# The scan's gradient is handed to TensorE whole, and TensorE's groups of a chunk stand in another order

### What is the reference?

```python
def _ln_l2_bwd(Z, tgt, g, b):
    D = Z.shape[-1]
    mu = Z.mean(-1, keepdims=True)
    var = ((Z - mu) ** 2).mean(-1, keepdims=True)
    std = jnp.sqrt(var + EPS_IN)
    xh = (Z - mu) / std
    gxh = (g * xh + b - tgt) * g
    return (D * gxh - gxh.sum(-1, keepdims=True) - xh * (gxh * xh).sum(-1, keepdims=True)) / (D * std)
...
def step(carry, inp):
    W1c, b1c = carry
    xq, xk, xv, et = inp
    Z1 = xk @ W1c + b1c
    grad = _ln_l2_bwd(Z1, xv - xk, g, bb)
    Attn1 = jnp.tril(xq @ xk.swapaxes(-1, -2))
    b1_bar = b1c - jnp.tril(et) @ grad
    Z1_bar = xq @ W1c - et * Attn1 @ grad + b1_bar
    last_eta = et[..., -1, :, None]
    W1n = W1c - (last_eta * xk).swapaxes(-1, -2) @ grad
    b1n = b1c - (last_eta * grad).sum(-2, keepdims=True)
    return ((W1n, b1n), xq + _ln(Z1_bar, g, bb, EPS_IN))
```

### What was edited?

DVE no longer forms a tail. It computes y first, then the statistics, a centred yc and a centred zc; ACT scales m by rq into `mq`; the gradient is zc times e, less mq, and PE gets it in one group for z. Centring now goes through SCALAR_TENSOR_TENSOR, and the factor HD is in g2. POOL writes two kinds of masked pairs, not three. PE's list of a chunk becomes: z, causal pairs, bias, half an output bias (chunks 0, 1, 4, 5), mean sum, state update, queries, products, keys.

```diff
-        mask = sb("pair_mask", [P, 3, PW])
+        mask = sb("pair_mask", [P, 2, PW])
...
-        pair = sb("pairs", [P, 2, CH, 3, PW])
-        pair_q = sb("pairs_scaled", [P, 2, PW])
+        pair = sb("pairs", [P, 2, CH, 2, PW])
         zb = sb("zbar", [P, 2, CH, HD])
         st = sb("st", [P, 6])
-        y, yc, junk = (sb("sc_" + n, [P, HD]) for n in ("y", "yc", "junk"))
-        m, t3, grad = (sb(n, [P, 2, HD]) for n in ("lead", "tail", "grad"))
-        ysum, root, rq, r4, zmean, e = (sb("sc_" + n, [P, 1]) for n in ("ysum", "root", "rq", "r4", "zmean", "e"))
+        y, yc, zc, m, mq, junk = (sb("sc_" + n, [P, HD]) for n in ("y", "yc", "zc", "m", "mq", "junk"))
+        grad = sb("grad", [P, 2, HD])
+        ysum, root, rq, r4, e = (sb("sc_" + n, [P, 1]) for n in ("ysum", "root", "rq", "r4", "e"))
...
-                    for s, kind in enumerate((0, 1, 0)):
+                    for s in range(2):
                         out = pair[:, p, half * HALF:(half + 1) * HALF, s, :]
-                        raw = raw_sb[:, half, :, kind * CS:(kind + 1) * CS]
+                        raw = raw_sb[:, half, :, s * CS:(s + 1) * CS]
...
                         act.wait_ge(stat_done, c + 1)
                         nc.scalar.activation(root[:], st[:, 2:3], ACT.Sqrt).then_inc(root_ready, 1)
-                        nc.scalar.mul(zmean[:], st[:, 1:2], ZW / HD).then_inc(zmean_ready, 1)
                         act.wait_ge(rq_ready, c + 1)
                         nc.scalar.activation(r4[:], rq[:], ACT.Square).then_inc(r4_ready, 1)
                         if c > 0:
                             state_out(c)
-                        if n % HALF == 0:
-                            act.wait_ge(pair_ready, 2 * T + n // HALF + 1)
-                        nc.scalar.activation(pair_q[:, n % 2, :], pair[:, p, n, 2, :], ACT.Copy,
-                                             scale=rq[:]).then_inc(pair_q_ready, 1)
+                        act.wait_ge(m_ready, c + 1)
+                        nc.scalar.activation(mq[:], m[:], ACT.Copy, scale=rq[:]).then_inc(mq_ready, 1)
...
-                                         wsb[half, w, r // 2, :], start=(n % HALF == 0), stop=False, skip_group_check=True)
-
-                def through_z(out, with_pairs, term, stop):
+                                         wsb[half, w, r // 2, :], start=False, stop=False, skip_group_check=True)
+
+                def through_z(out, pairs, grads):
                     for r in range(PAIRS):
-                        last = nc.tensor.matmul(out[rows_of(r)], with_pairs[rows_of(r)], term[rows_of(r)], start=False, stop=stop)
+                        last = nc.tensor.matmul(out[rows_of(r)], pairs[rows_of(r)], grads[rows_of(r)], start=False, stop=True)
                     return last
...
                 def through_zbar(p, n):
                     for r in range(PAIRS):
                         nc.tensor.matmul(zbar(n)[rows_of(r)], pair[rows_of(r), p, n, 1, :], grad[rows_of(r), n % 2, :],
-                                         start=False, stop=False, skip_group_check=True)
+                                         start=(n % HALF == 0), stop=False, skip_group_check=True)
...
                         end = c == TILES * CH - 1
+                        pe.wait_ge(grad_ready, c + 1)
+                        if n % HALF == 0:
+                            pe.wait_ge(pair_ready, 2 * T + n // HALF + 1)
                         if not end:
-                            pe.wait_ge(lead_ready, c + 1)
-                            pe.wait_ge(pair_q_ready, c + 1)
-                            through_z(z_of(n + 1), pair_q[:, n % 2, :], m[:, n % 2, :], stop=False)
-                            pe.wait_ge(tail_ready, c + 1)
-                            through_z(z_of(n + 1), pair[:, p, n, 0, :], t3[:, n % 2, :], stop=True).then_inc(z_ready, 1)
-                        pe.wait_ge(grad_ready, c + 1)
+                            through_z(z_of(n + 1), pair[:, p, n, 0, :], grad[:, n % 2, :]).then_inc(z_ready, 1)
+                        if n % HALF == 0 and T > 0:
+                            pe.wait_ge(zb_ready, 2 * T if n else 2 * T - 1)
+                        through_zbar(p, n)
+                        if c < TILES * CH - 2:
+                            pe.wait_ge(sum_ready, c + 1)
+                            add_b(z_of(n), (n + 1) % CH)
+                        if n % HALF < 2 and not (T == 0 and n < HALF):
+                            end_half(1 - n // HALF, n % HALF)
+                        products_here = n >= HALF and T < TILES - 1
+                        first = 2 * (n - HALF)
+                        if products_here and n == CH - 1 and p == 1:
+                            mean_sum()
                         if not end:
                             if n == 0:
                                 pe.wait_ge(kblk_ready, (T + 1) * 2)
                             state_update(p, n).then_inc(w_updated, 1)
-                        if n % HALF == 0 and (T > 0 or n > 0):
-                            pe.wait_ge(zb_ready, 2 * T if n else 2 * T - 1) if 2 * T > 0 else None
-                        if end:
+                        else:
                             pe.wait_ge(w_copied, c + 1)
                         queries_base(p, n, n % 2)
-                        through_zbar(p, n)
-                        if c < TILES * CH - 2:
-                            pe.wait_ge(sum_ready, c + 1)
-                            add_b(z_of(n), (n + 1) % CH)
-                        if n >= HALF and T < TILES - 1:
-                            first = 2 * (n - HALF)
+                        if products_here:
                             if n == HALF:
                                 pe.wait_ge(kqE_ready, 4 * (T + 2))
                             if first % HALF == 0:
...
                                 pe.wait_ge(kq_loaded[p], kq_in(T + 2))
                             products(T + 1, 1 - p, first)
                             last = products(T + 1, 1 - p, first + 1)
-                            if n == CH - 1 and p == 1:
-                                pe.wait_ge(sum_ready, c + 1)
-                                last = mean_sum()
                             if n % 2 == 1:
                                 last.then_inc(raw_done, 1)
                         if c < TILES * CH - 2:
                             pe.wait_ge(w_copied, c + 2)
                             keys_base(z_of(n), *here(n + 2), (n + 1) % 2)
-                        if n % HALF < 2 and not (T == 0 and n < HALF):
-                            end_half(1 - n // HALF, n % HALF)
...
-                step(nc.vector.scalar_tensor_tensor(out=g2[:], in0=g2[:], scalar=-1.0, in1=g2[:], op0=ALU.mult, op1=ALU.mult))
+                step(nc.vector.scalar_tensor_tensor(out=g2[:], in0=g2[:], scalar=-float(HD), in1=g2[:], op0=ALU.mult, op1=ALU.mult))
...
                         dve.wait_ge(z_ready, c + 1)
-                        nc.vector.bn_stats(st[:], twice).then_inc(stat_done, 1)
                         if n == 0:
                             dve.wait_ge(g2_ready, T + 1)
                         nc.vector.tensor_tensor_reduce(out=y[:], in0=z, in1=g2l[:, p, n, :], scale=1.0, scalar=0.0,
                                                        op0=ALU.mult, op1=ALU.add, accum_out=ysum[:]).then_inc(y_done, 1)
+                        nc.vector.bn_stats(st[:], twice).then_inc(stat_done, 1)
+                        dve.wait_ge(y_done, c + 1)
+                        nc.vector.scalar_tensor_tensor(out=yc[:], in0=ysum[:].broadcast_to([P, HD]), scalar=-1.0 / HD, in1=y[:],
+                                                       op0=ALU.mult, op1=ALU.add).then_inc(yc_done, 1)
                         dve.wait_ge(stat_done, c + 1)
                         nc.vector.reciprocal(rq[:], st[:, 2:3]).then_inc(rq_ready, 1)
-                        dve.wait_ge(y_done, c + 1)
-                        nc.vector.tensor_scalar(yc[:], y[:], float(HD), ysum[:], ALU.mult, ALU.subtract).then_inc(yc_done, 1)
+                        nc.vector.scalar_tensor_tensor(out=zc[:], in0=st[:, 1:2].broadcast_to([P, HD]), scalar=-ZW / HD, in1=z,
+                                                       op0=ALU.mult, op1=ALU.add).then_inc(zc_done, 1)
                         dve.wait_ge(root_ready, c + 1)
                         dve.wait_ge(yc_done, c + 1)
-                        nc.vector.scalar_tensor_tensor(out=m[:, n % 2, :], in0=u, scalar=root[:], in1=yc[:],
-                                                       op0=ALU.mult, op1=ALU.add).then_inc(lead_ready, 1)
-                        dve.wait_ge(lead_ready, c + 1)
+                        nc.vector.scalar_tensor_tensor(out=m[:], in0=u, scalar=root[:], in1=yc[:],
+                                                       op0=ALU.mult, op1=ALU.add).then_inc(m_ready, 1)
+                        dve.wait_ge(m_ready, c + 1)
                         dve.wait_ge(r4_ready, c + 1)
```

(18 more changed lines are left out.)

### What did one profiled run look like?

How to read it: one execution, slowest core, us unless ns; L and a number is a source line. 1 busy time by engine, 2 the same in 40 slices (tenths; PEclk the granted TensorE clock), 3 DMA queues, 4 the chain that set the end, 5 groups by cost and what they waited for, 6 DMA issues and landing times. The chain is left out here.

```text
span 3384.7 us, 139400 instructions
## 1 busy us (share of the span) xinstructions
PE 2357.1 (70%) x55376; PEld 1785.1 (53%) x55376; DVE 2964.3 (88%) x10609; ACT 1253.5 (37%) x5613; POOL 1189.5 (35%) x1525
## 2 busy tenths in 40 slices
PE   0000000577776599999999999999999999846689
PEld 0000000344444377777777777777777777623379
DVE  8799999788889788888888888888888888779976
ACT  0300200255555344444444444444444444334455
POOL 0000000288888633333333333433433433244400
PEclk9999999999999755555555555555555555567689
DMA  4000000233333312212122122122122122132212
GB/s 157 0 0 0 0 0 0 73 130 131 131 135 127 119 37 41 43 42 44 41 42 43 41 43 44 40 42 43 41 42 44 40 43 43 31 127 93 87 56 103
DMA packets 380023, 197.92 MB, mean 58 GB/s; under 512 B 260016, under 2 KB 349368, under 8 KB 378296
## 3 DMA queue, kind: packets, MB, share of 16 engines
q1 hardware_dynamic: 369400, 189.38, 19.5%
q10 hardware_dynamic: 10048, 0.43, 0.2%
HBM read 98.14 MB, written 91.52 MB: 56 GB/s over the span
## 5 line engine op out<-in xcount | busy, mean ns | idle before, releaser
L1010 POOL TENSOR_TENSOR scan_pairs<-scan_raw_sb,scan_pair_mask 128x128 f32<-128x128 f32 x588 | 253.2, 457 | 1092.5 <-ACT scan_raw_sb L1049 1092.5
L1072 ACT ACTIVATE scan_sc_root<-scan_st 128x1 f32<-128x1 f32 x784 | 159.0, 203 | 806.0 <-DVE scan_st L1274 802.2
L1148 PE MATMUL scan_z_ps<-scan_lead,scan_pairs_scaled 32*32 32x32 f32 x6264 | 363.9, 245 | 5.0 <-DVE scan_lead L1285 3.4
L1002 POOL TENSOR_SCALAR scan_kq_blocks<-scan_kq_compact,constants 128x256 f32<-128x256 f32 x392 | 354.6, 920 | 9.3 <-DMA scan_kq_compact<-dram_kq_features 9.3
L728 PE MATMUL ps_qk<-constants,proj_w_nat 128*128 128x128 f32 x8 | 2.2, 435 | 509.5 <-DMA proj_b_row<-in_ttt_b_dram 509.5
L1154 PE MATMUL scan_w_ps<-scan_grad,scan_k_rows 32*64 32x32 f32 x6264 | 342.8, 300 | 1.0 <-DVE scan_grad L1295 0.6
L1148 PE MATMUL scan_z_ps<-scan_tail,scan_pairs 32*32 32x32 f32 x6264 | 281.5, 245 | 81.8 <-DVE scan_tail L1293 81.0
L424 DVE SCALAR_TENSOR_TENSOR pool<-pool,limits 128x12768 f32<-128x12768 f32 (+2 forms) x24 | 322.1, 13421 | 12.5 <-ACT pool L409 11.7
L1148 PEld LDWEIGHTS scan_z_ps<-scan_lead,scan_pairs_scaled 32*32 32x32 f32 x6264 | 275.2, 143 | 54.9 <-DVE scan_lead L1285 13.4
L1285 DVE SCALAR_TENSOR_TENSOR scan_lead<-scan_rows,scan_sc_root,scan_sc_yc 128x32 f32<-128x32 f32 x784 | 213.8, 273 | 84.0 <-DVE scan_sc_yc L1282 3.2
L1154 PEld LDWEIGHTS scan_w_ps<-scan_grad,scan_k_rows 32*64 32x64 f32 x6264 | 237.9, 200 | 66.1 <-DVE scan_grad L1295 1.5
(11 more groups left out here) (287 smaller groups left out, 6250.8 us busy)
## 6 DMA issues: line engine op xcount, KB each, us to landing
dram_scan_rows<-proj_row SPq DMA_DIRECT2D x98, 272.0 KB, 2.1
scan_rows<-dram_scan_rows SPq DMA_DIRECT2D x784, 34.0 KB, 2.0
dram_kq_features<-proj_kqT SPq DMA_DIRECT2D x98, 256.0 KB, 2.1
scan_kq_compact<-dram_kq_features SPq DMA_DIRECT2D x196, 128.0 KB, 2.4
image<-in_x_dram SPq DMA_DIRECT2D x8, 1568.0 KB, 19.7
dram_q_tokens<-proj_qk_rotated SPq DMA_DIRECT2D x98, 128.0 KB, 1.7
dram_scan_outputs<-scan_zbar SPq DMA_DIRECT2D x784, 16.0 KB, 1.6
fin_z<-dram_scan_outputs SPq DMA_DIRECT2D x14, 896.0 KB, 5.0
```

The source lines that it names most:

```text
L1002: nc.gpsimd.tensor_scalar(kqE[:, p, :, :, j // 2, j % 2, :], kqc[:, j // 2, :, p * CH:(p + 1) * CH, :], k.chan_head[:, j % 2:j % 2 + 1], N ...
L1010: last = nc.gpsimd.tensor_tensor(out.rearrange("p n (h i) -> p n h i", i=CS), raw.rearrange("p n (o i) -> p n o i", o=1).broadcast_to([P, ...
L1148: last = nc.tensor.matmul(out[rows_of(r)], with_pairs[rows_of(r)], term[rows_of(r)], start=False, stop=stop)
```

### What were the times without the change?

| what | value |
|---|---|
| median of 3 runs | 3388.56 us (3388.31 to 3390.05) |
| the profiled execution | 3386.47 us, its span 3384.7 us |
| PE busy | 2357.1 us, 70% of the span |
| PEld busy | 1785.1 us, 53% |
| DVE busy | 2964.3 us, 88% |
| ACT busy | 1253.5 us, 37% |
| POOL busy | 1189.5 us, 35% |
| granted TensorE clock, 1500 to 2500 us | 0.50 of full speed |
| in 1500 to 2000 us, inside the scan | PE 472.38, DVE 440.06, ACT 209.62, POOL 189.62 us busy |

### Faster or slower?

Change in run time: +0.34%.

The changed kernel takes 3400.87 us (median of 8 runs, 3398.03 to 3402.09) against 3388.47 us for the kernel before (8 runs, 3387.88 to 3390.26): a ratio of 1.0034, interval 1.0023 to 1.0045. It is slower by 12 us; 3352 us was forecast.

What follows compares the result with a forecast made beforehand. VectorE's chain with one last z matmul group was taken to set a quiet chunk, TensorE's queue adding to others. Mean chunk 2.26 to 2.22 us, 784 x 0.045 or about 35 us off 3388.56, gave 3352 us, range 3290 to 3420.

Steps and rivals of the forecast that it cites:

- A quiet chunk, one that nothing holds up, goes from 2.10 to about 2.08 us: Scan, undisturbed chunk: gradient waits for e and mq, then 0.25 and 0.50 us follow; a gain of only 0.02 us.
- the gradient 1.33 us behind the first reader of z: Scan, quiet chunk: m ends at 0.71 + 0.25, ACT's scaling takes 0.32; with handoffs the gradient starts near 1.33 us.
- The state copy holds mq in four of eight chunks, 0.14 us a chunk on average: Scan, ACT: state update behind the output bias makes the copy ahead of mq about 0.3 us late in those chunks.
- The 0.42 us that was taken for a half of the output bias: Scan, TensorE: time claimed for each output bias half, in four of eight chunks, now ahead of the state update.
- The strongest way to be slower: Scan: state copy holds mq in every chunk; mean 2.35 us, about 3455 us; slower by over 0.2% had chance 0.29.
- stalls and the z groups that wait behind TensorE's other work should go: Scan, VectorE and TensorE: yc averages 305 ns against 0.24 us when quiet; its stalls and z's waits were to vanish.

### Why was the prediction wrong?

**The main cause of the result.** The change made the kernel 12 us slower, 3400.87 against 3388.47 us, because a new place in TensorE's list cost more than the rest of the change gained. In the changed kernel TensorE's list has the two halves of the output bias ahead of the state update. The halves stand in the lists of chunks 0, 1, 4 and 5 of a tile's eight; so in the chunk that follows each (places 1, 2, 5 and 6 of a tile) the update, and with it ScalarE's copy of the state, comes late, the copy by 0.38 us or more; the copy stands ahead of mq (the scaled lead m) in ScalarE's list, so mq comes late by 0.28 us or more, and the gradient needs mq. With the output bias put back to the list's end, and nothing else, the kernel took 3298.7 us, a ratio of 0.9738 to the kernel before, where the changed one has 1.0034. With the bias left where the change put it, and mq and the copy exchanged on ScalarE, it took 3308.9 us (0.9773). By the ratios these give back 100 and 88 us of the 116 (0.148 x 784) that the late chunks cost where little of GpSimd's work disturbs them. The chain is cut at two different links, so it is shown, not argued.

**A quiet chunk, one that nothing holds up, goes from 2.10 to about 2.08 us: right, in part by luck.** In place 4 the mean is 2.07 us. The forecast had the gradient 1.33 us behind the first reader of z (now y, z times the rates), with 0.05 for all handoffs between engines. It starts at 1.37: from mq's end to the gradient alone there are 0.15 us, and m's earlier start, 0.62 instead of 0.71, made up for most of it. From the gradient's end to the next y it takes 0.45 us, not 0.50.

**The state copy holds mq in four of eight chunks, 0.14 us a chunk on average: right, and slightly small.** The 0.42 us that was taken for a half of the output bias is the time of two of its four matmuls; all four took 0.62 us after the change. The state update came 0.42 us late all the same, as it starts 0.55 us behind the output bias (it starts 0.26 behind the bias of z in a quiet chunk, and the output bias 0.13 behind that). With GpSimd's work cut to a quarter or less the effect stands alone: those four take 2.43, 2.37, 2.35 and 2.36 us, the others 2.08 on average; the whole mean is 2.228, so (2.228 - 2.08) = 0.148. The strongest way to be slower, the copy holding mq in every chunk, didn't come: the other four places take 2.07 to 2.09 us there.

**yc's "stalls and the z groups that wait behind TensorE's other work should go": this step failed, in its first half.** The z group does now start as soon as the gradient is there, 0.30 to 0.31 us behind its start on average where the gradient isn't stretched. But VectorE's stalls were put at nothing, as if they came with yc (the centred y) in its form TENSOR_SCALAR and would go with it. They didn't. Before the change, yc took 0.24 us in quiet places and 0.42 to 0.44 on average in places 1 and 7. As SCALAR_TENSOR_TENSOR, yc is quicker when alone (0.17 us, not 0.24), and it still stretches while GpSimd works, to 0.32 us on average in place 3; m stretches to 0.43 in place 2, the gradient there to 0.38, and the running sum of gradients to 0.49 in place 6. zc (the centred z), whose large input is PSUM, keeps its 0.17 us throughout, and so does the dot product for e its 0.25. yc's own stretch fell from 0.065 us a chunk (305 less 240 ns) to 0.028 (202 less 174); how much of that is the form, and how much that GpSimd now works beside other instructions, no run separates. The Trainium skill, page "SBUF — State Buffer", section "Who interferes with whom", says that a VectorE instruction with two SBUF inputs contends with a GpSimd instruction that reads SBUF; the trace agrees: yc, m, the gradient and the running sum, which stretch (yc from 0.17 to 0.32 us, m from 0.25 to 0.43), each read two tensors from SBUF, and those with z from PSUM among their inputs don't stretch. Before the change yc read one tensor and one value a partition, and stretched too; no run here separates that form.

**What that was worth.** The forecast put zero for it. With GpSimd's work cut to a quarter or less, the mean chunk went from 2.281 to 2.228 us; 0.053 x 784 is 42 us, and the runs say 39 (ratios 1.0034 against 0.9919 to the kernel before). The forecast missed by 49 us, 3352 against 3400.87. These 42 are most of it, and the late chunks, 0.148 against 0.14, are another 6. The stall also lengthens the path of the state: a running sum (L1295) stretched to 0.49 us holds the bias group (L1113), and the state update now stands behind that group as well:

```profile
...
2014.19 0.87 POOL L1007 TENSOR_TENSOR scan_pairs<-scan_raw_sb,scan_pair_mask 128x128 f32<-128x128 f32 x2 [7.96 <-ACT scan_raw_sb L1046]
2014.20 0.49 DVE L1295 SCALAR_TENSOR_TENSOR scan_grad_sum<-scan_grad,scan_last_rate,scan_grad_sum 128x32 f32<-128x32 f32 x1
...
2014.74 0.33 PE L1113 MATMUL scan_z_ps<-scan_grad_sum,constants 32*32 32x32 f32 x8
...
```

In place 7 the copy starts 0.89 us behind y on average, and mq at 1.00; with little work for GpSimd they start at 0.69 and 0.91.

**The sum with what was measured.** Quiet chunk 2.08, late chunks 0.148, GpSimd 0.053 make 2.281, against 2.263 before: 784 x 0.018 is 14 us slower, where the runs show 12. These terms are taken from the changed kernel and the one with little work for GpSimd, so that they add up to 2.281 is no test. Before the change a mean chunk took 0.18 us more than 2.08, and after it 0.201; without the 0.053 that were put at nothing it would have been 0.148. So that term decided the sign.

**Of the two halves of the change** the whole gradient, with the lists of VectorE and ScalarE that go with it, is a clear gain: alone, with TensorE's old list, the kernel took 3311.1 us (0.9776). The new list took all of it away again, by one group in the wrong place: without that group's move, the rest of the new order took another 12 us off (3298.7).

### What carries over to other kernels?

When an in-order engine serves two chains, look at what stands ahead of the instruction that the critical chain needs: here an operation with ample slack of its own (the state copy) became critical through its place in ScalarE's list, once its producer on TensorE came 0.42 us or more later. Before regrouping one engine's list, follow each moved group's consumer to the list it waits in. And don't book a neighbour's interference as gone when only the instruction's form changes: find out which instructions stretch, what they read and what runs beside them, and ask whether the new ones read the same memories.

### What did the runs show of the hardware?

- Groups of four small fp32 matmuls (eight records each) start 0.13 us apart when the tile shape stays (z, then causal pairs, both 32*32), and 0.26 to 0.37 us apart when it changes, at a granted clock of 0.50. The Trainium skill, page "TensorEngine Tiling (Array Packing)", section "Key Properties", says that a change of tiling mode drains TensorE; the longer distances, 0.26 to 0.37 against 0.13 us, agree with that. On the whole kernel little hung on it: two orders with different numbers of such changes lie 12 us apart (3311.1 and 3298.7).
- Beside GpSimd's work a VectorE instruction of 32 elements a partition with two inputs in SBUF (m) went from 0.25 to 0.50 us; the same kind of instruction with its large input in PSUM (zc) stayed at 0.17 us.
- Which VectorE instruction is hit depends on where GpSimd's spreading of keys and queries (3.65 us from start to end in one tile) falls, and that shifts when the chunks beside it get shorter: with mq ahead of the copy, places 1 and 2 take 2.26 and 2.13 us instead of 2.51 and 2.49, and m took 0.59 us on average in place 3 and 0.26 in place 2, against 0.26 and 0.43 in the changed kernel.
